# Seven-product expert feed-forward: slice loads on GpSimd's queue, a finer wait for P2, other places for HT2 and HT4

### What is the reference?

```python
h = x                                                  # (64, 64, 256) float32
g = jnp.einsum('bsd,edf->ebsf', h, Wg)
u = jnp.einsum('bsd,edf->ebsf', h, Wu)
expert_outs = jnp.einsum('ebsf,efd->ebsd', jax.nn.silu(g) * u, Wd)
expert_output = jnp.einsum('be,ebsd->bsd', gating_probs, expert_outs)
shared = jnp.einsum('bsf,fd->bsd', jax.nn.silu(h @ Sg) * (h @ Su), Sd)
sg = shared_gate_prob[:, :, None]
out = x + (1.0 - sg) * expert_output + sg * shared
```

### What does the change do?

Seven-product groups begin at FIRST = NP = 4, and the operands of the additional task (the down sums of expert 1) are prepared in the groups of expert 0; the tables of preparation places change. The loads of gate and up slices are called for by GpSimd instead of the sync engine. P2 waits for the copy of P1 and no longer for the sum of P1 and P5. In VectorE's order add_p15 moves behind add_u2, and the low halves of HT2 and HT4 move forward; HT4's rounding moves one unit forward in ScalarE's order. The store of the x operands moves from f = 2 to f = 5.

```diff
-    FIRST, END = 2 * NP, NG - 1
+    FIRST, END = NP, NG - 1
...
         def task(k):
-            if k < 2 * NF:
-                return divmod(k, NF)
-            e, i = divmod(k - 2 * NF, NF + 1)
-            return e + 2, i - 1
+            if k < NF:
+                return 0, k
+            e, i = divmod(k - NF, NF + 1)
+            return e + 1, i - 1
...
-        PREP_FIRST = ((0, 1, 2), (3, 4, 5), (6, 7, 8), (8, 9, 10), (11, 12, 13), (14, 15, 16), (16, 17, 18), (19, 20, 21))
-        PREP_LATER = (0, 4, 6, 8, 12, 14, 16, 20, 22)
+        PREP_FIRST = ((0, 1, 2), (3, 4, 5), (6, 7, 8), (8, 9, 10), (11, 12, 13), (14, 15, 16), (16, 17, 18), (19, 20, 21),
+                      (22, 22, 23))
+        PREP_LATER = ((0, 0, 0), (4, 4, 5), (6, 6, 7), (8, 8, 8), (12, 12, 13), (14, 14, 15), (16, 16, 16), (20, 20, 21),
+                      (22, 22, 23))
         def prep_units(k):
             e, s = task(k)
             base = (e - 1) * NP * NF + NF
-            if e == 1:
-                return [base + r for r in PREP_FIRST[s]]
-            r = base + PREP_LATER[s + 1]
-            return [r, r, r + 1]
+            return [base + r for r in (PREP_FIRST if e == 1 else PREP_LATER)[s + 1]]
...
-                if 1 <= g < NP and f == 2:
+                if 1 <= g < NP and f == 5:
                     store_x(g)
...
-                if NF <= n + 3 < NU:
-                    load_gu(n + 3)
...
-                        if e > 1:
-                            load_ds(e)
+                        load_ds(e)
...
+        @block.gpsimd
+        def _(pool):
+            for n in range(NF, NU):
+                e, s = n // NF // NP, n % NF
+                pool.wait_ge(p_done[3], n - 3)
+                if e == 0:
+                    pool.wait_ge(gu_stored[n % 4], 16 * (NF // 4))
+                else:
+                    pool.wait_ge(split_hi_stored, 16 * (task_of(e, s) - NF + 1))
+                    pool.wait_ge(split_lo_stored, 16 * (task_of(e, s) - NF + 1))
+                pool.dma_start(gu_w[:, n % 4].bitcast(F32),
+                               w_scratch[e % 2 * NF + s, :, :, :NGU * P]).then_inc(gu_landed[n % 4], 16)
...
@@ down_product, tensor engine
-                elif p in (2, 6):
+                elif p == 2:
+                    pe.wait_ge(p1_taken, j + 1)
+                elif p == 6:
                     pe.wait_ge(p15_added, j + 1)
@@ scalar engine
                 if fourth:
-                    round_operand(HT4, g)
                     round_h(0, m)
...
                     if third:
                         round_operand(HT3, g)
+                        round_operand(HT4, g)
@@ vector engine
                     sum_h(HT2, g)
                     sum_h(HT4, g)
                     rest_operand(HB21, g)
-                    add_p15(g)
                 if fourth:
+                    rest_operand(HT4, g)
                     rest_operand(HB22, g)
                     add_total(g)
                 add_u2(n)
...
+                if third:
+                    add_p15(g)
+                    rest_operand(HT2, g)
                 if fourth:
-                    rest_operand(HT4, g)
                     rest_h(0, m)
                     add_u1(n)
                     multiply(0, n)
...
                     if third:
-                        rest_operand(HT2, g)
                         rest_operand(HT3, g)
```

More of the change, by code:

```diff
@@ L205, in task @@
         def task(k):
-            if k < 2 * NF:
-                return divmod(k, NF)
-            e, i = divmod(k - 2 * NF, NF + 1)
-            return e + 2, i - 1
+            if k < NF:
+                return 0, k
+            e, i = divmod(k - NF, NF + 1)
+            return e + 1, i - 1
         def task_of(e, s):
-            return e * NF + s if e < 2 else 2 * NF + (e - 2) * (NF + 1) + s + 1
+            return s if e == 0 else NF + (e - 1) * (NF + 1) + s + 1
         NK = task_of(NE, -1)
@@ L322, in store_gu @@
                 sp.dma_start(w_scratch[s, :, :, :NGU * P], gu_w[:, s % 4].bitcast(F32)).then_inc(gu_stored[s % 4], 16)
[L324 to L333, removed]
             def load_dn(e, s):
@@ L357, in scratch_free @@
                 if s < 0:
-                    if e > 2:
-                        sp.wait_ge(ds_landed, 16 * (e - 2))
+                    if e > 1:
+                        sp.wait_ge(ds_landed, 16 * (e - 1))
                 elif e > 1:
@@ L521, in down_product @@
                 if raw is None:
-                    pe.wait_ge(ds_landed, 16 * (g // NP - 1))
+                    pe.wait_ge(ds_landed, 16 * (g // NP))
                     hi, lo = (ds_w[:, i, a * P:(a + 1) * P] for i in range(2))
```

### What does the profiler show before the change?

One profiled execution on the slowest core, in us unless ns is written; L12 is line 12 of the kernel. 1 busy time (PEld: TensorE's weight loads), 2 busy tenths in 40 slices (PEclk: granted clock), 3 DMA queues, 4 the chain that ended last, 5 costly groups with the idle time before them and its releaser, 6 DMA issues.

```text
span 2202.2 us, 29844 instructions
## 1 busy us (share of the span) xinstructions
PE 2171.7 (99%) x9447; PEld 1768.1 (80%) x9447; DVE 1645.5 (75%) x2693; ACT 1342.0 (61%) x2438; POOL 0.2 (0%) x4
## 2 busy tenths in 40 slices
PE   9999999999999999999999999999999999999999
PEld 7888788888777888878777877888777877788887
DVE  8877466767778777776787778776877778776667
ACT  6656555655666666665666666665666566665554
POOL 0000000000000000000000000000000000000000
PEclk9999999999999999999999999999999999999999
DMA  8888956797687866787778867786678767785542
GB/s 307 314 308 286 371 188 242 299 350 268 239 324 297 323 246 242 275 310 273 259 285 333 307 239 282 280 311 249 236 303 326 285 250 301 302 329 224 203 173 108
DMA packets 147146, 608.05 MB, mean 276 GB/s; under 512 B 11504, under 2 KB 27888, under 8 KB 134128
## 3 DMA queue, kind: packets, MB, share of 16 engines
q1 hardware_dynamic: 146848, 605.63, 74.0%
q10 hardware_dynamic: 144, 0.52, 0.1%
HBM read 467.17 MB, written 141.03 MB: 276 GB/s over the span
## 4 chain that ended last, share of the span: by engine, by line
PE 89%; DVE 6%; issue 2%; ACT 1%; DMA 1%; DVEq 0%; SPq 0%; ACTq 0%
PE gu_ps L482 19%; PE gu_ps L484 19%; PE gu_ps L483 19%; PE down_ps L493 9%; PE down_ps L494 9%; PE down_ps L495 9%; PE down_ps L540 2%; PE down_ps L541 1%; PE down_ps L542 1%; DVE hsum L812 1%; DVE hop L812 1%; DMA w_scratch<-split 1%; DVE u L979 1%; DVE h L987 1%; DVE split L812 1%
## 5 line engine op out<-in xcount | busy, mean ns | idle before, releaser
L482 PE MATMUL gu_ps<-xop,gu_w 128*128 128x512 f32 x2016 | 786.7, 390 | 6.9 <-ACT gu_ps L748 2.9
L484 PE MATMUL gu_ps<-xop,gu_w 128*128 128x512 f32 x2016 | 784.8, 389 | 0.0
L483 PE MATMUL gu_ps<-xop,gu_w 128*128 128x512 f32 x2016 | 784.8, 389 | 0.0
L973 DVE TENSOR_TENSOR u<-p_sb,gu_ps 128x512 f32<-128x512 f32 x288 | 197.5, 686 | 401.9 <-PE gu_ps L484 400.7
L987 DVE TENSOR_TENSOR h<-u,h 128x512 f32<-128x512 f32 x576 | 395.3, 688 | 94.9 <-ACT h L805 84.8
L482 PEld LDWEIGHTS gu_ps<-xop,gu_w 128*128 128x128 f32 x2016 | 378.4, 188 | 92.8 <-ACT gu_ps L748 5.6
L805 ACT ACTIVATE h<-gu_ps 128x512 f32<-128x512 f32 x288 | 172.1, 598 | 445.8 <-PE gu_ps L484 445.8
L484 PEld LDWEIGHTS gu_ps<-xop,gu_w 128*128 128x128 f32 x2016 | 378.4, 188 | 79.8
L483 PEld LDWEIGHTS gu_ps<-xop,gu_w 128*128 128x128 f32 x2016 | 378.5, 188 | 78.1
L812 DVE TENSOR_TENSOR hop<-h,hop 128x512 fp32r<-128x512 f32 x549 | 376.1, 685 | 27.5 <-ACT hop L686 26.8
L493 PE MATMUL down_ps<-hop,dn_w 128*128 128x512 f32 x936 | 364.3, 389 | 0.6 <-DVE hop L812 0.6
(11 more groups left out here) (62 smaller groups left out, 1328.8 us busy)
## 6 DMA issues: line engine op xcount, KB each, us to landing
gu_w<-w_scratch SPq DMA_DIRECT2D x280, 896.0 KB, 8.2
xop<-x_scratch SPq DMA_DIRECT2D x32, 3584.0 KB, 18.6
w_scratch<-split SPq DMA_DIRECT2D x128, 576.0 KB, 9.3
acc_scratch<-out_acc SPq DMA_DIRECT2D x32, 1024.0 KB, 10.1
out_acc<-acc_scratch SPq DMA_DIRECT2D x32, 1024.0 KB
stage<-w SPq DMA_DIRECT2D x72, 384.0 KB, 3.1
dn_w<-w_scratch SPq DMA_DIRECT2D x64, 256.0 KB, 8.6
x_scratch<-xop SPq DMA_DIRECT2D x4, 3584.0 KB, 15.6
```

What stands on the lines that cost most here:

```text
L482: nc.tensor.matmul(out, gu_w[:, s, 0, c], xop[:, x, b, 0], start=first, stop=False, skip_group_check=True)
L483: nc.tensor.matmul(out, gu_w[:, s, 1, c], xop[:, x, b, 0], start=False, stop=False, skip_group_check=True)
L484: return nc.tensor.matmul(out, gu_w[:, s, 0, c], xop[:, x, b, 1], start=False, stop=True, skip_group_check=True)
L973: nc.vector.tensor_tensor(u2[:], p7_sb[:], gu_ps[:, BY, :], ALU.add).then_inc(u2_done, 1)
```

### How fast was the old version?

| | before |
|---|---|
| time, median of 3 (lowest, highest) | 2203.78 us (2203.37, 2205.56) |
| profiled execution, its own time | 2203.95 us |
| profiled span | 2202.2 us |
| PE (TensorE) busy | 2171.7 us, 99%, 9447 matmuls |
| DVE (VectorE) busy | 1645.5 us, 75% |
| ACT (ScalarE) busy | 1342.0 us, 61% |
| POOL (GpSimd) busy | 0.2 us |
| queue q1 (hardware dynamic) | 605.63 MB, 74.0% of 16 engines |
| gu_w from w_scratch | 280 transfers of 896 KB, 8.2 us to landing |

### Did it help?

Run time went down by 0.84%.

| | before | after |
|---|---|---|
| time, median (lowest, highest) | 2204.63 us (2203.37, 2205.56), 4 runs | 2185.89 us (2184.66, 2187.97), 4 runs |
| ratio, with its 95% interval | | 0.9916 (0.9899 to 0.9934) |
| profiled execution, its own time; span | 2203.95; 2202.2 us | 2184.97; 2183.1 us |

A forecast was written before the change was run, and what follows sets the result against it. TensorE, busy 99% of the span, bounds the kernel by matmuls issued and holes between them. 2203.8 - 41 - 2.7 = 2160 us; with some 15% of the holes and a microsecond or two back, 2168 us, range 2159 to 2186.

The forecast's parts named there:

- holes in the seven-product groups: TensorE at P2, P6 and P4: about 1.5 us lost per group, 41 us in all; priced singly, 37 us; all should nearly close.
- the forecast's prices for one hole of each kind: TensorE's loss per hole: 0.95 us at P2 (18 times), 0.44 at P6 and 0.3 at P4 (27 times each).
- four more seven-product groups: Down projection: four more groups turn seven-product, each saving three matmuls of 0.2267 us, 2.7 us in all.
- the sum: Full success: 2203.8 us less 41 us of holes and 2.7 us of matmuls saved, 2160 us.
- the term for what comes back: Some 15% of the holes remain or reappear, plus a microsecond or two of DVE crowding in the first expert.
- the fuller first expert: First expert prepares nine tasks instead of eight: a microsecond or two of new DVE crowding.
- The forecast's strongest rival: GpSimd's queue causes a 0.2 us stall in each of 280 units: 56 us lost, 2220 us; chance of slower 0.06.

### Why the forecast gain was twice the measured one

**What was right.** The forecast said that TensorE sets the time, that undisturbed matmuls start 0.2267 us apart, and that holes in the seven-product groups cost 37 to 41 us: at P6 and P4 in each of 27 groups, at P2 in 18 of them. Summed over the starts of the trace before, they are 37.1 us, and the forecast's prices for one hole of each kind (0.95, 0.44 and 0.3 us) are met. It said that the change closes them nearly: after it they are 0.0. It said that four more seven-product groups save 2.7 us of matmuls: there are 9435 matmuls for 9447. So the mechanism of the gain was right. Its size was taken a little too large: the sum used 41 us, the excess per group over 27 groups, and 37.1 us was in the holes themselves. The gross gain was 39.8 us, against 43.7 in the sum.

**The step that failed** is the term for what comes back: some 15% of the holes, 6 us, and a microsecond or two for the fuller first expert, with no place named where a hole could reappear. In truth 16.1 us came as new holes at S1, a product that the forecast doesn't mention, and 5.6 us more at the end of the first expert: 21.7 us in all, against some 8. Of the 17 us by which the gain was missed, some 14 us are this term and some 4 us the size of the holes.

**The main cause: the low halves of the weight preparation were moved out of one chain into another.** Before, VectorE made them (1.43 us) at the end of unit f = 1, ahead of the sums that P2 waited for. The change made them at the end of unit f = 0, in three of four groups. There they stand ahead of HT1; ScalarE's rounding of HT1 waits for that, and in ScalarE's fixed order the copy that TensorE's next product S1 needs stands behind the rounding. TensorE lost 0.68 to 1.25 us in each of 21 groups. With only these three places put back, the kernel took 2174.5 us instead of 2185.9, the 21 waits were gone, and P2 lost 0.26 us in each of those groups. The prediction looked for what the low halves would free, and not for who stands behind them in the new place. The trace of before was enough for that: there ScalarE's copy ended 0.59 us before S1 started, in every seven-product group, so 1.43 us put in front of HT1 had to show at S1.

**The second cause: the ninth task of the first expert.** More groups with seven products need the sums of expert 1's down weights prepared, a ninth task. ScalarE comes to the last task's rounding in unit 30, and by the program it must wait until the store of the task before has left the split buffer:

```profile
250.49 0.72 ACT L647 CAST split<-stage 128x640 fp32r<-128x640 f32 x1 [7.81 <-issue]
```

The row names no releaser, but the store is what it waited for: it was called for at 230.59 us and landed 19.8 us later, at 250.4 us. In the queue it stood right behind the 3.5 MB store of x:

```profile
230.13 0.42 SPq L369 DMA_DIRECT2D x_scratch<-xop  x1
230.59 0.42 SPq L365 DMA_DIRECT2D w_scratch<-split  x1
```

The transfer engines were busy 96% of 220 to 252.9 us, and 97% of the same stretch before the change. TensorE stood for 6.1 us; from 253.3 to 258.6 us it had a granted clock of 0.53, near its lower level of 1.2 GHz, where matmuls started 0.43 us apart. Both together cost 8.9 us, where the kernel before lost 3.3. With the ninth task and the four additional seven-product groups taken out again (and the low halves one unit later), this loss became 0 and the kernel took 2166.4 us against 2174.5 with them. So this part of the change costs 8 us net: 2.7 us of matmuls saved, 11 us of waiting caused in that pair.

It takes the ninth task, but not it alone. With the store of x put back at f = 2 and nine tasks, the wait moved from 253 to 237 us and TensorE lost 8.7 us. Before the change, with eight tasks and that store at f = 2, the same wait for the store behind it was there, shorter (ScalarE idle for 4.8 us up to 231.96 us). With eight tasks and the store of x at f = 5, the store behind it still took 20.5 us, but no task came after it. So what the rows point to is a task whose rounding must follow the store behind x; no run leaves the store of x out or moves it past both.

**The finer wait of P2 is what the gain hangs on.** With P2 waiting for the addition again, and the rest as changed, the kernel took 2218.4 us, 32.5 us more, since the addition now comes later in VectorE's order. The finer wait and the new order are one edit.

**GpSimd's queue: harmless to the engines, as forecast, but not without a part.** The forecast's strongest rival was that this queue stalls TensorE in each of 280 units, 56 us. Nothing of it came: the slices landed in 6.3 us, TensorE had no wait for them, and VectorE's operations kept their length (L973 took 686 ns before and 687 after). By itself the queue is worth nothing: with the low halves one unit later, the kernel took 2174.5 us with it and 2173.8 without. With the low halves in their new place it was worth 94 us (2185.9 against 2279.6), because there the store of one task must land before the low halves of the next, one unit later. With the slices on the sync engine that store was called for 0.63 us later and took 3.0 to 5.4 us longer to land. The slice load ahead of it was then called for only 0.62 us before it, held back by a load that waited for VectorE; GpSimd called for it 3.98 us before. In that trace TensorE's longer stops made up some 70 us of the loss, and the slower matmuls behind them, at the lower clock, some 30 us.

The Trainium skill says in DMA: Bandwidth & Descriptors, section "Issuing engines are not separate DMA queues", that calling from several engines only saves the time it takes to initiate the transfers. The pair 2174.5 and 2173.8 us agrees; the pair 2185.9 and 2279.6 us doesn't, since an engine that calls for transfers in order also waits in order: here it held back the slice loads. The same page, section "Queues, rings and completion order", says that a transfer engine takes turns between the queues it has work for; that fits the store's shorter landing beside a second queue, but no run here takes the turns apart from the slice's earlier start.

**What stays open.** Whether the longer landing of the store on the sync engine comes of the shared queue or only of the slice that is under way with it. How much of the wait at the end of the first expert is chance: in three kernels that don't differ up to that point (the change as it is, with the coarse wait of P2, and with the low halves one unit later) it was 6.1, 7.7 and 9.2 us, one trace each.

### What carries over to other kernels?

When work is moved out of the way of one wait in an engine's fixed order, list what now stands behind it in the new place, on that engine and on the engines that it releases, and read how much room each of these has: here 0.59 us, for 1.43 us of work. A full wait removed is seldom a full wait won. Where the bottleneck engine is at 99%, count the distances between its starts and not its waits: here 0.80 us of wait was 1.04 us of loss. Price an added task by the buffer it must get through, and not by its operations alone: the ninth task through a one-deep buffer, behind a 3.5 MB store, cost 11 us where the matmuls saved were worth 2.7.

### What did the runs show of the hardware?

A stop of TensorE of 6.1 us was followed by some 5 us at a granted clock of 0.53, while the stops of up to 1.1 us in the steady part weren't followed by that: it adds 2.6 us to the loss of 6.3. With the slices on the sync engine, 13 of the 14 stops of 4.3 to 6.4 us had matmuls 0.43 us apart right behind them; behind the shortest, of 4.3 us, the next ones started 0.34 and 0.23 us apart. And a short stop costs more than the profile's wait: a distance between starts of 1.04 us is shown as 0.65 us of idle time, since 0.39 us is the modelled length of the last matmul, of which only 0.2267 would have been spent anyway; the next matmul starts 0.1 us late as well.
